# An attention and mixture-of-experts layer on eight cores: the first input rebuilt, later inputs prepared in one wide pass into two buffers

**Profiler page.** How to read it: one execution, slowest core, us unless ns; L and a number is a source line. 1 busy time by engine, 2 the same in 40 slices (tenths; PEclk the granted TensorE clock), 3 DMA queues, 4 the chain that set the end, 5 groups by cost and what they waited for, 6 DMA issues and landing times.

```text
span 286.0 us, 6292 instructions; the slowest of 8 cores (281.1 to 286.0 us)
## 1 busy us (share of the span) xinstructions
PE 250.6 (88%) x2071; PEld 183.3 (64%) x2071; DVE 226.1 (79%) x738; ACT 171.6 (60%) x406; POOL 160.5 (56%) x333
## 2 busy tenths in 40 slices
PE   2387689879788986999999999999999979999996
PEld 1034364546445563868887667778776759998995
DVE  5876669988989999899787899998766787676441
ACT  2135489577868947495764958695828696521320
POOL 6427689477585937672929264936666361222141
PEclk9995999979999997999999999999999999999999
DMA  5999999970000003000000001000000000000000
GB/s 80 173 186 249 274 329 235 247 133 2 0 2 0 21 4 85 2 1 2 0 3 0 18 3 39 0 2 2 3 0 18 2 18 2 3 1 2 15 5 18
DMA packets 6896, 15.63 MB, mean 55 GB/s; under 512 B 1424, under 2 KB 3568, under 8 KB 6736
## 3 DMA queue, kind: packets, MB, share of 16 engines
q0 software_dynamic: 2304, 5.24, 11.7%
q1 hardware_dynamic: 4560, 9.99, 11.4%
HBM read 19.60 MB, written 0.52 MB: 70 GB/s over the span
## 4 chain that ended last, share of the span: by engine, by line
PE 61%; DVE 19%; ACT 8%; issue 4%; SPq 3%; DMA 3%; POOL 2%; ACTq 0%; DVEq 0%
PE bank L1233 17%; PE bank L1195 9%; PE bank L1245 8%; PE bank L1158 6%; PE bank L1186 6%; PE bank L1314 5%; PE bank L1207 4%; DVE stats L817 3%; PE bank L1358 3%; DVE raw L827 2%; SPq L365 2%; PE bank L1116 2%; ACT raw L688 2%; DVE xp L763 2%; ACT cat L586 2%
## 5 line engine op out<-in xcount | busy, mean ns | idle before, releaser
L1195 PE MATMUL bank<-w_attn,xp 128*128 128x512 f16 x192 | 56.5, 424 | 11.5 <-DVE xp L763 8.4
L1233 PE MATMUL bank<-xnT,w_up 128*128 128x128 f32 x448 | 55.1, 277 | 0.0
L1233 PEld LDWEIGHTS bank<-xnT,w_up 128*128 128x128 f32 x448 | 52.3, 192 | 1.2
L453 POOL TENSOR_TENSOR act_ff<-gu,combs 128x256 f32<-128x256 f32 x28 | 21.1, 757 | 49.5 <-DVE gu L860 37.2
L817 DVE BATCH_NORM_STATS2 stats<-raw 128x6 f32<-128x128 f32 x192 | 41.2, 278 | 6.1 <-ACT raw L556 5.9
L1158 PEld LDWEIGHTS bank<-ident,raw 128*128 128x128 f32 x192 | 24.4, 151 | 25.1 <-DVE raw L827 10.2
L1158 PE MATMUL bank<-ident,raw 128*128 128x128 f32 x192 | 32.4, 295 | 7.9 <-DVE raw L827 4.8
L586 ACT ACTIVATE cat<-bank,inv_smooth 128x128 bf16<-128x128 f32 x128 | 35.7, 384 | 5.3 <-PE bank L1207 5.3
L548 ACT ACTIVATE qkT<-bank,vec,ln_scale 128x512 f32<-128x512 f32 x48 | 38.1, 795 | 0.8 <-PE bank L1158 0.7
L1195 PEld LDWEIGHTS bank<-w_attn,xp 128*128 128x128 f16 x192 | 18.5, 106 | 31.1 <-issue 16.5
L556 ACT ACTIVATE raw<-bank 128x512 f32<-128x512 f32 x48 | 29.2, 609 | 14.1 <-PE bank L1195 11.7
(11 more groups left out here) (129 smaller groups left out, 446.4 us busy)
## 6 DMA issues: line engine op xcount, KB each, us to landing
w_attn<-in_w_blocks POOLq DMA_DIRECT2D x12, 256.0 KB, 11.5
w_kv<-in_kv_blocks SPq DMA_DIRECT2D x4, 512.0 KB, 10.1
w_proj<-in_proj_blocks POOLq DMA_DIRECT2D x4, 512.0 KB, 14.1
w_up<-in_w1T SPq DMA_DIRECT2D x1, 1760.0 KB, 16.3
w_up<-in_w3T SPq DMA_DIRECT2D x1, 1760.0 KB, 24.5
w_down<-in_w SPq DMA_DIRECT2D x1, 1664.0 KB, 28.1
xin<-in_x SPq DMA_DIRECT2D x4, 128.0 KB, 5.4
cin<-in_cond SPq DMA_DIRECT2D x4, 128.0 KB, 4.7
```

The costliest lines, as they stand in the source:

```text
L1195: last = nc.tensor.matmul(dst, xp[:, ty, part, c, :], w_attn[:, i, c, :], start=(c == 0 and part == 0), stop=(c == KC - 1 and part == 1))
L1233: last = nc.tensor.matmul(dst, w_up[:, w, c, at:at + P], xnT[:, fu % 2, c, :], start=(c == 0), stop=(c == KC - 1))
```

**Starting point.**

| | before |
|---|---|
| median of 3 runs (lowest to highest) | 287.1 us (285.59 to 287.57) |
| the profiled execution's own time | 287.86 us |
| its span on the slowest core | 286.0 us (cores: 281.1 to 286.0) |
| PE, DVE, ACT, POOL busy | 250.6, 226.1, 171.6, 160.5 us |
| chain that ended last | PE 61%, DVE 19%, ACT 8%, issue 4%, SPq 3%, DMA 3%, POOL 2% |

**Reference program.**

```python
def _fp8_linear_pertensor(x, wq, w_scale, in_scale):      # in_scale: one number per input channel
    xq = fp8_e4m3(bf16(clip(x / in_scale, -448, 448)))
    return einsum('bsi,oi->bso', xq * in_scale, wq) * w_scale

def attention(h, cond):
    z = _ln(h, ln_w, ln_b)
    q, k, v = (linear(z) for own in_scale and weights of each)   # 16 heads of q, 8 of k and v, 128 wide
    core = gqa(_ln(q), _ln(k), v)                         # sequences of 64 tokens
    qx = linear(z)                                        # a fourth in_scale and weight
    kx, vx = split(cond @ w_kv_x.T)
    xout = gqa(_ln(qx), _ln(kx), vx)
    return linear(concat(core, xout), proj_smooth)        # back to 256 channels

def moe(h):
    w = softmax(h @ gate_w.T)  # of 8 experts the best 2, scaled to sum 1; a shared expert always
    return sum over chosen of w * (silu(h @ w1) * (h @ w3)) @ w2  +  shared(h)

x = x + attention(layernorm(x), ctx)
x = x + moe(layernorm(x))
```

**Modification.**

- Tile 0: ScalarE writes all four scaled inputs straight from the turned z, with the norm's weight and bias folded into the channel scales (`fold_scale`, `fold_shift`); VectorE rounds K, then Q, then V and X together; ScalarE makes the high parts of Q, V and X; the low parts of V and X come behind the third statistics. TensorE runs 9, 6 and 3 dummy matmuls (`keep_busy`) around the first projections.
- Tiles 1 to 3: z is turned one step earlier, at j = 1 behind the values instead of j = 2; all four types are scaled by one VectorE instruction, rounded together (1024 wide), and multiplied back by one instruction into f32 `xw` (at j = 2, behind the second norm's statistics). ScalarE copies `xw` into the high parts (f16) at j = 3, VectorE subtracts for the low parts. `xp` has two buffers; the separate pass for X is gone.
- The ten band transfers are issued before the expert weights, their three copies before `residual(1)`; TensorE waits for them at the first use instead of at the start of tile 2.

```diff
-        xp = sb("xp", [P, 4, 2, KC, P], F16)
+        xp = sb("xp", [P, 2, 4, 2, KC, P], F16)
+        xw = sb("xw", [P, 4, KC, P])
...
+            sp.wait_ge(pad_zeroed, 4)
+            for e in range(NE):
+                sp.dma_start(expert_rows[e:e + 1, I * e:I * e + I], ones_row[0:1, :]).then_inc(band_made, 16)
...
-            residual(1)
-            sp.wait_ge(pad_zeroed, 4)
-            for e in range(NE):
-                sp.dma_start(expert_rows[e:e + 1, I * e:I * e + I], ones_row[0:1, :]).then_inc(band_made, 16)
             sp.wait_ge(band_made, 16 * NE)
             for q in range(1, 4):
                 sp.dma_start(expert_rows[32 * q:32 * q + 32, :], expert_rows[0:32, :]).then_inc(bands_copied, 16)
+            residual(1)
...
+                def first_halves(count, s, tys):
+                    act.wait_ge(s, count)
+                    for ty in tys:
+                        for c in range(KC):
+                            last = act.activation(xp[:, 0, ty, 0, c, :], xq[:, ty, c, :], ACT.Copy,
+                                                  scale=in_factor[:, ty, c:c + 1])
+                    last.then_inc(first_high, 1)
...
+                if (t, j) == (0, 0):
+                    first_halves(5, first_others, (TV, TX))
...
-                if has(t + 1) and j == 2:
-                    act.wait_ge(z_transposed, by(1, t + 1, 1))
-                    act.wait_ge(xx_step, by(8, t, 1))
-                    act.wait_ge(xqkv_step, by(8, t, 1))
-                    for c in range(KC):
-                        last = act.activation(zT[:, c, :], bank[T_BANK[0]][:, c * P:c * P + P], ACT.Identity,
-                                              scale=vec[:, V_LNW + c:V_LNW + c + 1], bias=vec[:, V_LNB + c:V_LNB + c + 1])
-                    last.then_inc(zT_ready, 1)
+                if has(t) and has(t + 1) and j == 3:
+                    act.wait_ge(xqkv_step, by(8, t + 1, 7))
+                    act.wait_ge(proj_done, by(16, t - 1, 16))
+                    act.activation(xp[:, (t + 1) % 2, :, 0, :, :], xw[:, :, :, :], ACT.Copy).then_inc(high_ready, 1)
+
+                if (t, j) == (-1, 2):
+                    act.wait_ge(z_transposed, 1)
+                    act.wait_ge(fold_made, 2)
+                    for ty in (TK, TQ, TV, TX):
+                        for c in range(KC):
+                            last = act.activation(xs[:, ty, c, :], bank[T_BANK[0]][:, c * P:c * P + P], ACT.Identity,
+                                                  scale=fold_scale[:, ty, c:c + 1], bias=fold_shift[:, ty, c:c + 1])
+                        last.then_inc(first_scaled, 1)
+                    act.wait_ge(first_scaled, 4)
+                    act.sem_inc(zT_ready, 1)
+                    first_halves(5, first_queries, (TQ,))
...
+                if has(t) and has(t + 1) and j == 1:
+                    act.wait_ge(z_transposed, by(1, t + 1, 1))
+                    act.wait_ge(xqkv_step, by(8, t, 1))
+                    for c in range(KC):
+                        last = act.activation(zT[:, c, :], bank[T_BANK[0]][:, c * P:c * P + P], ACT.Identity,
+                                              scale=vec[:, V_LNW + c:V_LNW + c + 1], bias=vec[:, V_LNB + c:V_LNB + c + 1])
+                    last.then_inc(zT_ready, 1)
...
+                by_kind = inv_in[:, :].rearrange("p (a c) -> p a c", c=KC)
+                for dst, first in ((fold_scale, V_LNW), (fold_shift, V_LNB)):
+                    dve.tensor_tensor(dst[:, :, :], by_kind, vec[:, first:first + KC].unsqueeze(1).broadcast_to([P, 4, KC]),
+                                      ALU.mult).then_inc(fold_made, 1)
...
+                def first_low(s, count, ty):
+                    dve.wait_ge(s, count)
+                    for c in range(KC):
+                        last = dve.scalar_tensor_tensor(xp[:, 0, ty, 1, c, :], xq[:, ty, c, :], in_factor[:, ty, c:c + 1],
+                                                        xp[:, 0, ty, 0, c, :], ALU.mult, ALU.subtract)
+                    return last
+
                 def first_inputs():
-                    for i, ty in enumerate((TK, TQ, TV)):
-                        scaled_input(ty).then_inc(first_in, 1)
-                        dve.wait_ge(first_in, 8 * i + 1)
-                        for part in quantise(first_in, 0, xs[:, ty].rearrange(flat), xm[:, ty].rearrange(flat),
-                                             xq[:, ty].rearrange(flat), 8, 8 * i + 1, nothing):
-                            part()
-                        for part in split_input(first_in, 0, (ty,), 8 * i):
-                            part()
-                    dve.wait_ge(first_in, 24)
+                    def parts(s, a, b):
+                        kinds = "p a b c -> p (a b c)"
+                        return quantise(s, 0, xs[:, a:b].rearrange(kinds), xm[:, a:b].rearrange(kinds),
+                                        xq[:, a:b].rearrange(kinds), 8, 0, nothing)
+                    dve.wait_ge(first_scaled, 1)
+                    for part in parts(first_in, TK, TK + 1):
+                        part()
+                    dve.wait_ge(first_in, 5)
+                    for c in range(KC):
+                        last = dve.tensor_scalar(xp[:, 0, TK, 0, c, :], xq[:, TK, c, :], in_factor[:, TK, c:c + 1], None,
+                                                 ALU.mult)
+                    last.then_inc(first_in, 1)
+                    first_low(first_in, 6, TK).then_inc(first_in, 1)
+                    dve.wait_ge(first_scaled, 2)
+                    for part in parts(first_queries, TQ, TQ + 1):
+                        part()
+                    dve.wait_ge(first_scaled, 4)
+                    vclip, vbinade, vmagic, vpush, vpull = parts(first_others, TV, TX + 1)
+                    vclip()
+                    vbinade()
+                    first_low(first_high, 1, TQ).then_inc(first_queries, 1)
+                    vmagic()
+                    vpush()
+                    vpull()
+
+                def first_values():
+                    first_low(first_high, 2, TV).then_inc(first_others, 1)
+
+                def first_cross():
+                    first_low(first_high, 2, TX).then_inc(first_others, 1)
+                    dve.wait_ge(first_others, 7)
                     dve.sem_inc(xqkv_step, 8)
+                    dve.sem_inc(xx_step, 8)
...
-                        xqkv_step, t + 1, xs[:, 0:3].rearrange(whole), xm[:, 0:3].rearrange(whole),
-                        xq[:, 0:3].rearrange(whole), 8, 1, nothing)
-                if has(t) and j == 0:
-                    xclip, xbinade, xmagic, xpush, xpull = quantise(
-                        xx_step, t, xs[:, 3].rearrange(flat), xm[:, 3].rearrange(flat),
-                        xq[:, 3].rearrange(flat), 8, 1, nothing)
-
-
-                if has(t) and j == 1:
-                    xhi, xlo = split_input(xx_step, t, (TX,))
+                        xqkv_step, t + 1, xs[:, :].rearrange(whole), xm[:, :].rearrange(whole),
+                        xq[:, :].rearrange(whole), 8, 1, nothing)
                 yhi = ylo = nothing
+                def wide_product():
+                    by_kind = "p a c n -> p (a c) n"
+                    dve.wait_ge(xqkv_step, by(8, t + 1, 6))
+                    dve.tensor_tensor(xw[:, :, :, :].rearrange(by_kind), xq[:, :, :, :].rearrange(by_kind),
+                                      in_factor[:, :, :].rearrange("p a c -> p (a c)").unsqueeze(2).broadcast_to([P, 8, P]),
+                                      ALU.mult).then_inc(xqkv_step, 1)
+
                 if has(t) and has(t + 1) and j == 3:
-                    yhi, ylo = split_input(xqkv_step, t + 1, (TQ, TK, TV))
+                    def yhi():
+                        dve.wait_ge(high_ready, by(1, t, 1))
+                        for ty in (TK, TQ, TV, TX):
+                            last = dve.tensor_tensor(xp[:, (t + 1) % 2, ty, 1, :, :], xw[:, ty, :, :],
+                                                     xp[:, (t + 1) % 2, ty, 0, :, :], ALU.subtract)
+                        last.then_inc(xqkv_step, 1)
...
+                if (t, j) == (0, 0):
+                    first_values()
+                    first_cross()
...
-                if has(t) and j == 0:
-                    dve.wait_ge(zT_ready, by(1, t, 1))
-                    scaled_input(TX).then_inc(xx_step, 1)
-                if has(t + 1) and j == 2:
-                    dve.wait_ge(zT_ready, by(1, t + 1, 1))
-                    if t == -1:
-                        first_inputs()
-                    else:
-                        for ty in (TQ, TK, TV):
-                            last = scaled_input(ty)
-                        last.then_inc(xqkv_step, 1)
+                if (t, j) == (-1, 2):
+                    first_inputs()
...
+                if has(t) and has(t + 1) and j == 1:
+                    dve.wait_ge(zT_ready, by(1, t + 1, 1))
```

(83 more changed lines are left out.)

**Outcome.** Change in run time: -0.34%.

The changed kernel takes 285.76 us (median of 20 runs) against 287.1 us; the ratio is 0.9966, 95% interval 0.9951 to 0.9981. One of its runs took 314.92 us, with four cores at a granted clock of 0.82 to 0.83, and the ratio leaves it out. The change makes the kernel faster by a third of a per cent, about 1.0 us, where 7.5 us were forecast.

A forecast was written before the change was run, and what follows sets the result against it. VectorE was taken to set the pace before 110 us, with TensorE's idle time as ceiling, and TensorE after. From 287.1 us, 5 us for middle and bands and 2.5 us for the start gave 279.6 us, range 274.5 to 285.5 us.

The forecast's parts named there:

- behind 110 us: From 110 us on: TensorE is nearly always busy and the change takes nothing useful off it, so no gain there.
- the strongest case for a slower kernel: Slow dummies delay first projections 1.5 us; ScalarE's copy and z's turning each cost 0.8 us per tile: 290.5 us, slower 0.07.
- The start: Tile 0: first statistics end about 2 us earlier, dummies may bring the faster matmul rate early; 2.5 us counted.
- the middle: Before 110 us: wider preparation and rounding save VectorE about 4 us for each of two tiles; 5 us counted including band transfers.
- the bands: Start of tile 2: the 2.56 us wait for band transfers goes, part is returned; counted within 5 us with the tile preparation.

**Why the prediction was wrong.**

The prediction said 279.6 us: 2.5 us from a faster start, 5 us from less VectorE work and from TensorE's wait for the table of expert bands, and nothing lost behind 110 us. The kernel took 285.76 us against 287.1, ratio 0.9966.

**The main cause: a new stall in tile 2 gave back all that had been gained.** Up to the first scores of tile 2 the changed kernel was ahead by 3.5 us (median of the cores: 124.5 against 128.0 us). One quad later it was 0.2 us behind. The change turns z one step earlier. In tile 2 that puts the turned z into a PSUM bank that the spread of the expert weights needs next, while ScalarE reads it only behind a tanh, the values and four head scalings, at 132.72 us for a z turned at 128.60. TensorE waits 2.01 us for this on every core. Behind it the granted clock fell to 0.76 to 0.86 between 134 and 141 us on six of eight cores; on these the interval between the two quads' scores grew by 3.9 us, on the other two by 2.3 us. With ScalarE's read of that one z put ahead of the tanh, nothing else altered, the kernel took 282.0 us, ratio 0.9828 to the kernel before; the interval was 17.7 us as before the change, and the clock stayed at 1.00 there.

The step of the prediction that failed is the sentence that behind 110 us the change does nothing that matters. It looked at what the change removes from a full TensorE, not at what it puts into the order of a shared bank. The danger was named in the strongest case for a slower kernel (the z turned behind the values holding up a step), but as 0.8 us in each of three tiles; it was nothing visible in two and 2.0 us plus the clock in one. That case was also added up wrongly: 1.5 us and two causes of 0.8 us in three tiles make 293.4 us, not 290.5.

**The start: the right sum by luck.** 2.5 us were forecast and 2.5 us measured at the first scores. The prediction gave about 2 us to VectorE's order and left the net effect of the dummies open. The share was wrong: with the dummies left out the first scores start 2.1 to 2.3 us later and the kernel is 1.6 us slower. VectorE's order alone ended the first statistics 0.8 us earlier (core 0: at 18.4 us against 19.1) and started the first scores 0.4 us earlier (28.5 us against 28.9). With the dummies TensorE runs at the faster rate (0.24 us instead of 0.44 us for a 128x512 f16 matmul) not only for the queries' projections, but also behind the wait for the statistics, in the second step.

**Wrong: the middle.** Of the 5 us for the middle and the bands 1.0 us arrived, and the band transfers moved alone, as a kernel of its own (285.21 us), gave the same 1.0 us at the same mark. The wide preparation, then, gave nothing ahead of tile 2. Its saving was counted too large: the prediction multiplied mean durations to 7.0 us a tile, but the busy time of the same rows is 22.7 us for four tiles, 5.7 us a tile. The three wide groups that replace them take 4.1 us a tile, and the rounding went from 4.1 to 2.8, so 2.8 us a tile were saved and not 4. And the saving did not reach the end. The term treated VectorE's work as one sum that is on the path with a bit over half its weight. The runs show that its place decides:

- The work that went away (the separate preparation of the fourth input type in the first two steps of a tile, the high parts in the fourth) mostly ran in steps whose pace is set elsewhere. With all rounding of tiles 1 to 3 left out, the intervals ahead of tile 2 that hold no rounding stayed within 0.1 us.
- The third step now holds the rounding of all four types and the product of 1.36 us. There VectorE is on the path: without the rounding the interval from the scores of tile 0's third quad to those of its fourth fell by 1.8 us, without the product by 0.8 us. The old narrow scaling had filled the wait for ScalarE's exponential in that step; now VectorE idles 0.69 us there. It reaches the maximum over the third quad's scores 3.09 us behind their start on core 0, where it took 2.00 us before.
- In the same step GpSimd normalises its four heads, and this took 4.11 us beside the wide VectorE instructions against 2.27 us before; with the product alone left out it was 3.06 us, with the rounding left out 2.20 us. TensorE then waits 0.4 us for GpSimd's heads, ahead of the third quad's scores; leaving out the product made the interval up to these 0.2 us shorter. Over the run GpSimd's 64 such instructions went from 517 to 599 ns. The Trainium skill, "SBUF — State Buffer", section "Who interferes with whom", says that a VectorE tensor_tensor with both inputs in SBUF contends with GpSimd's reads, the pair of ports being an exclusive lock. By that rule the trace agrees in kind: the product, the two wide halves of the rounding and GpSimd's instruction all read SBUF, and a GpSimd operation of 0.21 us that fell beside the product, once the rounding was left out, took 1.08 us.

So from tile 0's third quad to its fourth the changed kernel needs 13.2 us on core 0 where it needed 12.0, and that used up what was won in tile 1's second step (11.7 against 12.2 us in the median). A rival reason, that the loop through GpSimd's statistics sets the pace everywhere, fell: with four of its small operations left out of each quad only the first three quads became faster ahead of tile 2, by 1.3 us together.

The premise that only TensorE counts behind 110 us was too strong as well: with the rounding left out, two later quads of tile 2 became 0.5 and 1.0 us faster.

Two things stay open. What paces tile 1's first two steps (11.3 and 11.7 us with and without GpSimd's four operations, the rounding or the product) is not known. And when the clock falls is shown only in part: it never fell there once the wait of 2.01 us was gone (on none of the 24 cores of three kernels in which ScalarE reads that z first), but the same wait on all eight cores was followed by a lower clock on six of them in the changed kernel, on five with GpSimd's operations left out and on two with the rounding left out. Why the others keep it, no run shows.

The 1.0 us that was measured sits in the slowest cores. Before the change four cores ran at a clock of 0.76 to 0.84 from 108 to 115 us, behind the wait on the bands and on VectorE, and needed 15.4 to 16.2 us for a quad that took the other four 14.2 to 14.3; after it no core fell there.

**What to carry to other kernels.**

When a producer is moved earlier, follow the buffer it writes on the reading engine: the order there has to move with it. Here one reordered read was worth 3.8 us, where the whole change without it had brought 1.0. And work saved on a busy engine counts by step: find the step in which that engine ends last, and check whether the rewrite puts more into it, even if the sum falls.

**What the hardware showed that was not expected.**

- A wait of 2.01 us on a TensorE that was busy before and behind it cost 2.3 us on cores that kept their clock and 3.9 us on the others: on core 1, 16 expert matmuls took 3.40 us behind it instead of 1.95, at a granted clock of 0.51 from 135 to 137 us, which means that TensorE spent nearly all of that stretch at 1.2 GHz, the lower of its two levels.
- Eighteen dummy matmuls (36 records in the trace), which occupied TensorE from 6.6 to 10.6, 12.1 to 13.6 and 15.2 to 16.0 us on core 1, made the kernel 1.6 us faster. They did not delay the first real projection, which starts at 10.43 us on that core, and at 9.9 to 11.1 us on the cores of the kernel without them.
- VectorE's wide instructions stretched GpSimd's f32 instructions beside them: 4.11 us for four of 128x128, against 1.76 us for the same four in tile 0's first step (core 0), where VectorE ran nothing beside them.
